# Edge pass of a graph network on one core: four items of six groups selected instead of four of twelve, with half of the one-hots made by ScalarE

## The chip, the cores and the metric

The kernel runs on one core of a Trainium2 chip. The metric is the device time of one execution in microseconds (us). The engines are TensorE (PE, with its weight loads listed as PEld), VectorE (DVE), ScalarE (ACT), GpSimd (POOL) and SyncE (SP). Three runs of the kernel before gave 12621.05, 12644.72 and 12648.49 us, so their median is 12644.72 us.

## The reference

Four graph layers run one after the other on 6250 nodes of 64 features, over 206250 edges sorted by destination. Only the first layer is touched by the change. Cut to what matters:

```python
h = jnp.maximum(_layernorm(x), 0.0)
e_in  = segment_softmax(edge_weight, dst, n)     # over the edges that arrive
e_out = segment_softmax(edge_weight, src, n)     # over the edges that leave
x = x + segment_sum(sqrt(e_in * e_out)[:, None] * h[src], dst, n)
# then: two attention layers (AGNN), a layer with 16 relation matrices, a layer with 32
```

For every edge the row `h[src]` must be fetched, multiplied by the edge's factor, and added to the row of its destination.

## The kernel before, in words

The kernel first sorts the edges into items of 128 edges each. All edges of an item belong to one block of 128 destination nodes. There are 1662 items, taken in 277 groups of six. Five passes then run over all groups: the edge pass (the first layer), two AGNN passes, and two plain passes (the relation layers). Only the edge pass is changed.

In the edge pass GpSimd gathers the source rows of an item from memory by one indirect DMA per item (L730), six per group, into a ring of six groups (`RING`). It may start on a group when the messages of the group six before are made (`msg_made`). VectorE then does for each group, which the code calls a turn: the one-hots of the destinations of the next group (L1214, `hot_d`), the messages of this group (L1284 to L1294, rows times factor), and the addition of the finished sums of the group two before (L1474). TensorE multiplies the messages by the one-hots, six products in float32 per group, 12 records in the trace (L1708).

A part of the items isn't gathered. For them the rows are picked out of a copy of the table that lies on the chip, by matrix products. The nodes of an item to be picked are spread over all partitions (`spread_nodes`, L1753 and L1754), four items at a time. For each of the 49 blocks of 128 nodes a one-hot of 128 x 512 in bfloat16 is made by comparing them with the block's node numbers (L1461, 'pick one-hot' below), and TensorE adds the block's rows to the four results: eight products for each pick one-hot, four of 128 columns (L1769) and four of 64 (L1770), in bfloat16. So four picked items, a batch, cost 49 pick one-hots and 392 products. A batch is spread over `WINDOW` = 12 turns, 4 or 5 pick one-hots a turn (`pick_cut`). At the end of a batch ScalarE copies the results out of PSUM (L870), and VectorE adds their three parts (L1465, L1467). Pick one-hots lie in a ring of eight (`HOTS`). In the kernel before there are 21 batches, so 84 items are picked, and 1578 are gathered.

The order of the work is written out by hand. `run_pass` calls each engine's steps in order for each turn, with an offset in groups, and every engine runs its own program; semaphores hold them together. Between the turns stand the steps of finished blocks of destinations (`blocks`): three short steps of ScalarE and four groups of short steps of VectorE every six turns. After the edge pass, GpSimd waits until the new table is stored, and goes on to the first AGNN pass.

Of the kernel before, what the change touches and what calls it, by code (L numbers as in the profile page):

```python
# [11 lines left out]
P = 128  # L12
ITEMS = 6
# [11 lines left out]
BEGUN = 12  # L25
WINDOW = 12
PICKED = 4
NORM_EPS = 1e-12
TINY = 2e-38
# [3 lines left out]
class Plan:  # L33


    def __init__(self, nodes, edges, rel_a, rel_b, bases):
# [35 lines left out]

        self.stride = WINDOW // PICKED
        self.first_pick = WINDOW + self.stride
        self.batches = (self.groups - self.first_pick) // WINDOW
        self.picks = self.batches * PICKED
        assert self.first_pick + self.stride * self.picks <= self.groups

    def pick_of(self, g):

        k, off = divmod(g - self.first_pick, self.stride)
        return k if off == 0 and 0 <= k < self.picks else None

# [29 lines left out]
def gnn_program(nc, x, src, dst, type_a, type_b, weight, beta, w_a, basis, coeff, w_self, bias, out):  # L113
# [19 lines left out]
    with ctx:  # L133
# [159 lines left out]
        WIDTH_P = PICKED * P  # L293
        HOTS = 8
        flat_hots = hot_t.rearrange("p s j e -> p (s j e)")
        pick_hots = [flat_hots[:, k * WIDTH_P:(k + 1) * WIDTH_P] for k in range(HOTS)]
        words = hot_score.rearrange("p s j n -> p (s j n)")
        digit_i = words[:, 0:2 * pl.picks].bitcast(I32)
        high_digit, low_digit = words[:, 256:256 + pl.picks], words[:, 384:384 + pl.picks]
        node_col = words[:, 512:512 + 2 * NB].bitcast(F32)  # L300
        ident_128 = words[:, 640:640 + P]
        assert 2 * pl.picks <= 256 and 2 * NB <= 128 and pl.picks <= 128
        pick_parts = kept[:, 0:PICKED * 3 * D].rearrange("p (k j q) -> p k j q", k=2, q=3 * D)
# [102 lines left out]
        digits_made, nodes_spread = sem("digits_made"), sem("nodes_spread")  # L406
        pick_hot_made, pick_hot_used = sem("pick_hot_made"), sem("pick_hot_used")
        picks_kept, picks_added = sem("picks_kept"), sem("picks_added")
# [337 lines left out]
        def _(act):  # L746
# [20 lines left out]
            def work(ps_):  # L767
# [93 lines left out]
                def idle(at):  # L861
                    pass

                def pick(at):
                    batch, u, _ = pick_cut(at)
                    if u == 0 and 0 < batch <= pl.batches:
                        act.wait_ge(pick_hot_used, batch * NB)
                        if batch > 1:
                            act.wait_ge(picks_added, 2 * (batch - 1))
                        nc.scalar.copy(pick_parts, p_picked).then_inc(picks_kept, 1)  # L870

                steps, blocks = [], {}
# [6 lines left out]
                steps += [(RING - 1, idle), (-2, idle)]  # L879
                if ps_.kind == EDGE:  # L880
                    steps.append((0, pick))
                if p == 0:
# [37 lines left out]
        def _(dve):  # L920
# [277 lines left out]
            def work(ps_):  # L1198
# [76 lines left out]
                def messages(at):  # L1275

                    if ps_.softmax:
                        dve.wait_ge(exp_made, done(e + at.g))
                        to, factor = msg[:, at.two, :, :], p_exp[:, at.two, :]
                    else:  # L1280
                        to, factor = msg_d[:, at.three, :, :], p_factor[:, at.three, :]
                        dve.wait_ge(half_gathered[at.slot], (ps_.gathers(at) + 1) * (16 * THREE))
                        dve.wait_ge(gathered[at.slot], ps_.landed(at))
                        v.tensor_copy(to[:, :, D], items(pdf[:, :, 2], at))  # L1284
                        dve.wait_ge(factor_kept, done(at.g))
                        k = pl.pick_of(at.g)
                        if k is not None:
                            v.tensor_tensor(to[:, 0:ITEMS - 1, 0:D], rows[:, at.slot, 0:ITEMS - 1, 0:D],
                                            factor[:, 0:ITEMS - 1].unsqueeze(2).to_broadcast([P, ITEMS - 1, D]), ALU.mult)
                            k = k % PICKED  # L1290
                            v.tensor_tensor(to[:, ITEMS - 1:ITEMS, 0:D], pick_rows[:, k // BANKED, k % BANKED:k % BANKED + 1, :],
                                            factor[:, ITEMS - 1:ITEMS].unsqueeze(2).to_broadcast([P, 1, D]), ALU.mult).then_inc(msg_made, 1)
                            return
                    v.tensor_tensor(to[:, :, 0:D], rows[:, at.slot, :, 0:D],  # L1294
                                    factor.unsqueeze(2).to_broadcast([P, ITEMS, D]), ALU.mult).then_inc(msg_made, 1)
# [156 lines left out]
                def pick(at):  # L1452

                    batch, u, cut = pick_cut(at)
                    for b in cut:
                        n = batch * NB + b
                        if b == 0:
                            dve.wait_ge(nodes_spread, batch + 1)
                        if n >= HOTS:
                            dve.wait_ge(pick_hot_used, n - HOTS + 1)  # L1460
                        v.tensor_scalar(pick_hots[n % HOTS], p_nodes[batch % 2], node_col[:, b:b + 1], None,  # L1461
                                        ALU.is_equal).then_inc(pick_hot_made, 1)
                    if u == 1 and 0 < batch <= pl.batches:
# [54 lines left out]
            v.tensor_tensor(pick_low, h_sb[:, :, :], pick_hm[:, :, D:2 * D], ALU.subtract)  # L1518
            v.tensor_scalar(node_col, iota[:, 0:NB], float(P), lane[:, 0:1], ALU.mult, ALU.add)
            v.tensor_scalar(ident_128, iota[:, 0:P], lane[:, 0:1], float(P), ALU.is_equal, ALU.mult)  # L1520
            link(v.memset(acc[:, :], 0.0))
            dve.wait_ge(bins_begun, 16)
            dve.wait_ge(bins_loaded_d, 16)
            picked = pdi[:, pl.first_pick * ITEMS + ITEMS - 1::pl.stride * ITEMS, 0][:, 0:pl.picks]
            link(v.tensor_scalar(digit_i, picked, 7, None, ALU.arith_shift_right))
            link(v.tensor_copy(high_digit, digit_i))
            link(v.tensor_scalar(digit_i, picked, 127, None, ALU.bitwise_and))
            v.tensor_copy(low_digit, digit_i).then_inc(digits_made, 1)
            for b in range(LOCAL_TURNS):
# [22 lines left out]
        def _(pe):  # L1552
# [92 lines left out]
            def work(ps_):  # L1645
# [101 lines left out]
                def spread_nodes(batch):  # L1747

                    if batch > 1:
                        pe.wait_ge(pick_hot_made, (batch - 1) * NB)  # L1750
                    for k in range(PICKED):
# [5 lines left out]
                def pick(at):  # L1757
                    batch, u, cut = pick_cut(at)
                    for b in cut:
                        n = batch * NB + b  # L1760
                        pe.wait_ge(pick_hot_made, n + 1)
                        if b == 0 and batch:
# [8 lines left out]
                        last.then_inc(pick_hot_used, 1)  # L1771
                    if u == WINDOW - 4 and batch + 1 < pl.batches:
                        spread_nodes(batch + 1)
# [10 lines left out]
                else:  # L1784
# [3 lines left out]
                    if ps_.kind == EDGE:  # L1788
                        pe.wait_ge(digits_made, 1)
                        spread_nodes(0)  # L1790
                        steps.append((0, pick))
                    run_pass(pe, steps, blocks=blocks, last=in_turn)
# [42 lines left out]
```

## Time and profile before

| What | Value |
|---|---|
| median of three runs | 12644.72 us |
| the profiled execution, its own time | 12623.37 us |
| its span | 12621.1 us |
| busy: GpSimd, VectorE, TensorE, ScalarE | 74%, 53%, 61%, 20% |
| mean granted clock of TensorE | 0.524 of full speed |
| edge pass, first to last gather begun | 2180.36 to 4155.82 us |

The page sums busy time over the whole span, in which passes with different limits follow each other. The stretch from 2180 to 4156 us is the edge pass. A granted clock of 0.50 is TensorE at 1.2 GHz, and 1.00 is 2.4 GHz; a number between them is a mean over a stretch in which it stood now at the one and now at the other.

### The profile page before, as it was taken

What the parts mean: (1) busy time and instruction counts of PE and PEld (TensorE: products, weight loads), DVE (VectorE), ACT (ScalarE), POOL (GpSimd) and SP (SyncE); (2) the same over time, 40 slices, a digit from 0 to 9 for tenths busy, and PEclk for the clock granted to TensorE, in tenths of its full rate; (3) what the DMA queues carried; (4) which work ended last, traced back from release to release, by engine and by line L of the source; (5) the groups of instructions that cost most, each with busy time, mean ns of one, the idle gap of its engine ahead of it and who ended that gap; (6) DMA issues with size and microseconds to landing.
All of it is one profiled execution on the core that took longest, in us unless ns stands there. A gap on an engine that the chain in (4) does not pass through costs nothing. (4 is left out here: it accounts for less than half of the span.)

```text
span 12621.1 us, 139938 instructions
## 1 busy us (share of the span) xinstructions
PE 7641.7 (61%) x43234; PEld 6487.3 (51%) x43308; DVE 6685.7 (53%) x14351; ACT 2518.4 (20%) x5840; POOL 9347.9 (74%) x9849
## 2 busy tenths in 40 slices
PE   8430000777776788888788888865555554444444
PEld 2230000666665677777788888863333343333333
DVE  6991000777776678888788888852222222222221
ACT  0000000000000455555455555530000000000000
POOL 5777777777777677777677777767777776777777
PEclk5555555666666555555555555555555555555555
DMA  1001000111111322222322222232222222111112
GB/s 37 5 6 20 5 5 24 33 28 28 28 28 36 45 55 55 55 55 55 49 62 66 66 66 66 65 48 50 51 50 50 50 52 43 27 27 27 27 27 26
DMA packets 427683, 504.42 MB, mean 40 GB/s; under 512 B 234528, under 2 KB 244384, under 8 KB 415040
## 3 DMA queue, kind: packets, MB, share of 16 engines
q0 software_dynamic: 314816, 276.83, 15.3%
q1 hardware_dynamic: 97874, 214.09, 5.0%
q8 instruction: 383, 6.28, 0.2%
q10 hardware_dynamic: 14316, 4.81, 0.2%
q14 instruction: 294, 2.41, 0.1%
HBM read 394.74 MB, written 94.54 MB: 39 GB/s over the span
## 5 line engine op out<-in xcount | busy, mean ns | idle before, releaser
L730 POOL DMA_INDIRECT Z<-table,pd x4902 | 4626.2, 944 | 1570.2 <-issue 1487.2
L1708 PE MATMUL ps<-Z 128*128 128x65 f32 x9972 | 2206.5, 404 | 2682.5 <-DMA Z<-table_b,pd 1198.3
L1708 PEld LDWEIGHTS ps<-Z 128*128 128x128 f32 x9972 | 2069.6, 313 | 2985.5 <-issue 2351.8
L1214 DVE TENSOR_TENSOR Z<-ps,pd 128x768 f32<-128x768 f32 x831 | 794.0, 956 | 2833.9 <-PE ps L1708 2822.4
L703 POOL DMA_INDIRECT bins_dst<-slot_d x1612 | 1581.7, 981 | 590.6 <-issue 488.7
L730 POOL DMA_INDIRECT Z<-table_a,pd x1662 | 1568.5, 944 | 554.0 <-issue 548.2
L730 POOL DMA_INDIRECT Z<-table_b,pd x1662 | 1568.1, 944 | 542.5 <-issue 508.0
L1691 PE MATMUL ps<-Z 128*128 128x65 f32 x6648 | 1525.7, 417 | 246.2 <-DVE Z L1294 237.3
L1657 PE MATMUL ps<-pay_d,hot 128*128 x6648 | 1555.5, 424 | 129.3 <-issue 104.9
L1691 PEld LDWEIGHTS ps<-Z 128*128 128x128 f32 x6648 | 1467.9, 331 | 315.9 <-issue 293.3
L1657 PEld LDWEIGHTS ps<-pay_d,hot 128*128 128x128 f32 x6648 | 1463.3, 330 | 243.9 <-issue 242.7
L1804 PE MATMUL ps<-ident,pd 128*128 128x128 f32 (+1 forms) x13 | 3.9, 441 | 1241.9 <-DMA pd<-bins_dst 1239.5
L1461 DVE TENSOR_SCALAR hot_t<-ps,hot_score 128x512 bf16<-128x512 f32 x1029 | 699.1, 742 | 0.0
L1769 PE MATMUL ps<-pay_d,hot_t 128*128 128x128 bf16 x4116 | 650.8, 281 | 8.3
L1804 PEld LDWEIGHTS ps<-ident,pd 128*128 128x128 f32 (+1 forms) x13 | 2.4, 225 | 1243.4 <-issue 1239.9
L1770 PE MATMUL ps<-pads,hot_t 128*128 128x64 bf16 x4116 | 635.5, 245 | 0.0
L1223 DVE TENSOR_TENSOR prod<-Z,ps 128x384 f32<-128x384 f32 x554 | 306.1, 552 | 561.7 <-DMA Z<-table,pd 545.9
L1769 PEld LDWEIGHTS ps<-pay_d,hot_t 128*128 128x128 bf16 x4116 | 576.5, 142 | 35.5 <-DVE hot_t L1461 19.2
L1515 DVE CAST pay_d<-Z 128x3136 bf16<-128x3136 f32 x1 | 3.4, 3419 | 1095.8 <-DMA slot_d<-pay_d 1095.8
L1211 DVE TENSOR_TENSOR Z<-ps,pd 128x768 f32<-128x768 f32 x554 | 527.6, 952 | 56.5 <-PE ps L1691 55.8
L1241 DVE TENSOR_TENSOR hot_score<-Z,ps 128x768 bf16<-128x768 f32 x554 | 528.4, 954 | 19.1
L1246 DVE TENSOR_REDUCE ps<-ps 128x6 f32<-128x768 f32 x554 | 531.0, 958 | 0.0
(310 smaller groups left out, 10354.5 us busy)
## 6 DMA issues: line engine op xcount, KB each, us to landing
pay_d<-locals_ SPq DMA_DIRECT2D x92, 1152.0 KB
Z<-table,pd POOLq DMA_INDIRECT x4902
table_b<-pay_d SPq DMA_DIRECT2D x192, 256.0 KB, 2.4
Z<-table_a,pd POOLq DMA_INDIRECT x1662
Z<-table_b,pd POOLq DMA_INDIRECT x1662
bins_dst<-slot_d POOLq DMA_INDIRECT x1612, 2.1
table_a<-kept SPq DMA_DIRECT2D x94, 256.0 KB
slot_d<-pay_d SPq DMA_DIRECT2D x62, 91.0 KB, 1.9
```

Source lines behind the costliest of these rows:

```text
L703: nc.gpsimd.indirect_dma_start(bins_dst, bass.IndirectOffsetOnAxis(ap=slot_d[0:LANES, s, c, FIELDS:FIELDS + 1], axis=0), slot_d[0:LANES, s ...
L730: nc.gpsimd.indirect_dma_start(rows[:, at.slot, j, 0:width], None, ps_.table, bass.IndirectOffsetOnAxis(ap=pdi[:, g * ITEMS + j, ps_.colum ...
L1211: v.tensor_tensor(hot_f[:, at.three, :, :], every, nodes, ALU.is_equal).then_inc(hot_f_made, 1)
L1214: v.tensor_tensor(hot_d[:, at.three, :, :], every, nodes, ALU.is_equal).then_inc(hot_f_made, 1)
L1241: v.tensor_tensor(hot_score[:, at.two, :, :], hot_f[:, at.three, :, :], lifted[:, at.two, :].unsqueeze(2).to_broadcast([P, ITEMS, P]), ALU ...
L1246: v.reduce_max(gmax[:, at.two, :].rearrange("p (a j) -> p a j", a=2), p_v[:, :, 0:HALF * P].rearrange("p a (j e) -> p a j e", j=HALF), AX) ...
L1461: v.tensor_scalar(pick_hots[n % HOTS], p_nodes[batch % 2], node_col[:, b:b + 1], None, ALU.is_equal).then_inc(pick_hot_made, 1)
L1657: last = mm(p_row[:, at.two, j, :], hot_32[:, at.two, j, :], of_block, start=True, stop=True)
L1691: last = mm(to[:, bass.ds(offset_of(at, j), ROW)], hot_f[:, at.three, j, :], msg[:, at.two, j, :], start=False, stop=at.g > 1 or j == ITEM ...
L1708: last = mm(p_pair[:, at.three, bass.ds(offset_of(at, j), ROW)], hot_d[:, at.three, j, :], given, start=False, stop=j == ITEMS - 1)
L1769: mm(to[:, 0:2 * D], of_edges, pick_hm[:, b, :], start=False, stop=False)
L1770: last = mm(to[:, 2 * D:3 * D], of_edges, pick_low[:, b, :], start=False, stop=b == NB - 1 and k % BANKED == BANKED - 1)
```

## The change

A batch of four picked items is now spread over six turns instead of twelve. The first, second, fourth and fifth group of each six (`PICK_AT`) get their last item from it. This makes 44 batches: 176 items are picked and 1486 gathered. A turn has 8 or 9 pick one-hots. Those with an even number are made by VectorE as before, those with an odd number by ScalarE in two instructions, the absolute value of the difference of node numbers (into `far`) and then max(0, 1 - that). ScalarE reads the spread nodes from a copy in SBUF that it makes once for each batch (`keep_nodes`). The ring of pick one-hots keeps its eight places. On TensorE the step `pick` stands ahead of `sums_per_node` in each turn. The wait of `spread_nodes` for the one-hots of an earlier batch is dropped. The message of a picked item now waits for its batch's additions (`picks_added`), which VectorE itself has made a turn before.

```diff
-WINDOW = 12
+WINDOW = 6
 PICKED = 4
+PICK_AT = (0, 1, 3, 4)
...
-        self.stride = WINDOW // PICKED
-        self.first_pick = WINDOW + self.stride
+        self.first_pick = WINDOW + 2
...
+        kept_nodes = [flat_32[:, k * WIDTH_P:(k + 1) * WIDTH_P] for k in range(2)]
+        far = [flat_32[:, k * WIDTH_P // 2:(k + 1) * WIDTH_P // 2].bitcast(BF16) for k in (4, 5)]
...
+                def keep_nodes(batch):
+
+                    act.wait_ge(nodes_spread, batch + 1)
+                    nc.scalar.copy(kept_nodes[batch % 2], p_nodes[batch % 2]).then_inc(nodes_kept, 1)
+
                 def pick(at):
-                    batch, u, _ = pick_cut(at)
+                    batch, u, cut = pick_cut(at)
                     if u == 0 and 0 < batch <= pl.batches:
                         act.wait_ge(pick_hot_used, batch * NB)
                         if batch > 1:
                             act.wait_ge(picks_added, 2 * (batch - 1))
                         nc.scalar.copy(pick_parts, p_picked).then_inc(picks_kept, 1)
+                    for b in cut:
+                        n = batch * NB + b
+                        if n % 2 == 0:
+                            continue
+                        if b < 2:
+                            act.wait_ge(nodes_kept, batch + 1)
+                        nc.scalar.activation(far[n // 2 % 2], kept_nodes[batch % 2], ACT.Abs, bias=less_node[:, b:b + 1]).then_inc(far_made, 1)
+                        act.wait_ge(far_made, n // 2 + 1)
+                        if n >= HOTS:
+                            act.wait_ge(pick_hot_used, n - HOTS + 1)
+                        nc.scalar.activation(pick_hots[n % HOTS], far[n // 2 % 2], ACT.Relu, bias=ones[:, 0:1],
+                                             scale=-1.0).then_inc(pick_hot_made[1], 1)
+                    if u == WINDOW - 1 and batch + 1 < pl.batches:
+                        keep_nodes(batch + 1)
...
+                            dve.wait_ge(picks_added, 2 * (k // PICKED + 1))
                             k = k % PICKED
...
                     for b in cut:
                         n = batch * NB + b
-                        if b == 0:
-                            dve.wait_ge(nodes_spread, batch + 1)
+                        if n % 2:
+                            continue
+                        if b < 2:
+                            dve.wait_ge(nodes_kept, batch + 1)
...
                 def spread_nodes(batch):
 
-                    if batch > 1:
-                        pe.wait_ge(pick_hot_made, (batch - 1) * NB)
...
-                        pe.wait_ge(pick_hot_made, n + 1)
+                        pe.wait_ge(pick_hot_made[n % 2], n // 2 + 1)
...
-                    if u == WINDOW - 4 and batch + 1 < pl.batches:
+                    if u == WINDOW - 2 and batch + 1 < pl.batches:
                         spread_nodes(batch + 1)
...
-                        steps.append((0, pick))
+                        steps.insert(0, (0, pick))
```

On TensorE before, at the end of a group's sums in the edge pass: L1708 is a product of the sums, L1769 and L1770 are the products of the picks.

```order
L1708 MATMUL ps<-Z 128x65
L1708 ISA
L1708 MATMUL ps<-Z 128x65
L1769 MATMUL ps<-pay_d,hot_t 128x128
L1770 MATMUL ps<-pads,hot_t 128x64
L1769 MATMUL ps<-pay_d,hot_t 128x128
L1770 MATMUL ps<-pads,hot_t 128x64
L1769 MATMUL ps<-pay_d,hot_t 128x128
```

On TensorE after, in the fifth turn of a batch: L1798 and L1799 are the products of the picks, L1782 and L1783 spread the nodes of the next batch, L1709 opens the group's accumulator, L1739 is the first product of its sums. (The new kernel has more lines ahead, so the same statements have higher numbers.)

```order
L1799 MATMUL ps<-pads,hot_t 128x64
L1782 MATMUL ps<-hot_score 128x128
L1783 MATMUL ps<-ident_b,hot_score 128x128
L1782 MATMUL ps<-hot_score 128x128
L1783 MATMUL ps<-ident_b,hot_score 128x128
L1782 MATMUL ps<-hot_score 128x128
L1783 MATMUL ps<-ident_b,hot_score 128x128
L1782 MATMUL ps<-hot_score 128x128
L1783 MATMUL ps<-ident_b,hot_score 128x128
L458 TENSOR_LOAD packs
L1709 MATMUL ps<-zeros_b 128x390
L1739 MATMUL ps<-Z 128x65
```

Before, the picks of a turn stood behind its sums. Now its picks, twice as many, and the spreading stand ahead of them.

On ScalarE before, around the end of a batch: L817, L812, L833 and L843 are the steps of a finished block, L870 is the copy of the picked rows.

```order
L817 ACTIVATE Z<-Z 128x1
L812 ACTIVATE Z<-Z 128x64
L833 ACTIVATE Z<-Z,eps 128x1
L812 ACTIVATE Z<-Z 128x64
L843 ACTIVATE Z<-Z 128x1
L870 COPY kept<-ps 128x768
L817 ACTIVATE Z<-Z 128x1
L812 ACTIVATE Z<-Z 128x64
```

On ScalarE after, at the same place: L885 and L889 are the two instructions of an odd pick one-hot, the COPY of 128x512 (L870) keeps the nodes of the next batch, the COPY of 128x768 (L878) takes the picked rows.

```order
L885 ACTIVATE hot<-hot,hot_score 128x512
L889 ACTIVATE hot_t<-hot,ones 128x512
L885 ACTIVATE hot<-hot,hot_score 128x512
L889 ACTIVATE hot_t<-hot,ones 128x512
L885 ACTIVATE hot<-hot,hot_score 128x512
L889 ACTIVATE hot_t<-hot,ones 128x512
L870 COPY hot<-ps 128x512
L878 COPY kept<-ps 128x768
L885 ACTIVATE hot<-hot,hot_score 128x512
L889 ACTIVATE hot_t<-hot,ones 128x512
```

Before, ScalarE had only the short steps of blocks and one copy in twelve turns. Now four or five pairs of instructions stand in every turn, and the copy of the picked rows stands between the last pair of a batch and the first of the next.

## Rows read from the trace of the kernel before

**Rows 1.** Timeline of GpSimd: start, duration, line, idle before and its releaser.

```profile
2180.36 0.97 POOL L730 DMA_INDIRECT Z<-table,pd  x1 [4.02 <-DMA pd<-bins_dst]
...
4155.82 0.94 POOL L730 DMA_INDIRECT Z<-table,pd  x1 [1.64 <-DMA Z<-table,pd]
...
4181.95 0.94 POOL L730 DMA_INDIRECT Z<-table,pd  x1 [25.19 <-DMA table<-Z]
```

**Rows 2.** Waits from 2500 to 3500 us: total, times, longest.

```profile
POOL Z L730 <- issue: 244.1, 801, 0.3
...
DVE Z L1284 <- DMA Z<-table,pd: 225.8, 129, 3.1
```

**Rows 3.** Groups by line and shape, 2500 to 3500 us: busy, mean ns; idle before.

```profile
L730 POOL DMA_INDIRECT Z<-table,pd x801 | 756.2, 944 | 244.1 <-issue 244.1
L1461 DVE TENSOR_SCALAR hot_t<-ps,hot_score 128x512 bf16<-128x512 f32 x576 | 391.3, 742 | 0.0
...
L1288 DVE TENSOR_TENSOR Z<-Z,ps 128x320 f32<-128x320 f32 x47 | 22.5, 478 | 0.0
...
L870 ACT COPY kept<-ps 128x768 f32<-128x768 f32 x12 | 9.6, 798 | 102.5 <-PE ps L1770 102.5
...
L1467 DVE TENSOR_TENSOR kept<-kept 128x256 f32<-128x256 f32 x12 | 5.1, 425 | 0.4
```

**Rows 4.** Stretches: length, busy PE, PEld, DVE, ACT, POOL; granted clock; DMA share; GB/s.

```profile
2500.00:3000.00 500.00, 378.37 (x3268) 335.07 (x3269) 379.00 (x840) 21.57 (x90) 377.88 (x401) 0.63 0.16 28
3000.00:3500.00 500.00, 373.28 (x3295) 330.41 (x3294) 379.19 (x844) 21.02 (x87) 378.08 (x401) 0.65 0.16 28
4300.00:8300.00 4000.00, 3482.90 (x19624) 3223.71 (x19624) 3254.01 (x7815) 2142.78 (x4806) 2995.31 (x3175) 0.50 0.28 60
```

**Rows 5.** Timeline of TensorE in a turn at a granted clock of 0.50.

```profile
3003.16 0.50 PE L1678 MATMUL ps<-zeros_b 1*128 1x390 bf16 x1
3004.38 2.82 PE L1708 MATMUL ps<-Z 128*128 128x65 f32 x12 [0.71 <-DVE Z L1291]
3006.99 0.31 PE L1769 MATMUL ps<-pay_d,hot_t 128*128 128x128 bf16 x1
...
3007.17 0.29 PE L1769 MATMUL ps<-pay_d,hot_t 128*128 128x128 bf16 x1
...
3007.81 0.29 PE L1769 MATMUL ps<-pay_d,hot_t 128*128 128x128 bf16 x1
```

**Rows 6.** Timeline of TensorE in a turn at a granted clock of 1.00.

```profile
3025.59 1.55 PE L1708 MATMUL ps<-Z 128*128 128x65 f32 x12
3026.98 0.22 PE L1769 MATMUL ps<-pay_d,hot_t 128*128 128x128 bf16 x1
...
3027.23 0.22 PE L1769 MATMUL ps<-pay_d,hot_t 128*128 128x128 bf16 x1
```

**Rows 7.** Stretches of one microsecond: length, busy TensorE, granted clock, DMA share, GB/s.

```profile
3022.00:3023.00 1.00, 1.00 (x15) 0.50 0.23 33
...
3025.00:3026.00 1.00, 1.00 (x10) 1.00 0.17 33
...
3030.00:3031.00 1.00, 0.00 (x0) 1.00 0.19 33
...
3032.00:3033.00 1.00, 0.05 (x1) 0.50 0.19 33
```

**Rows 8.** Timeline of ScalarE at the start of the first AGNN pass.

```profile
4182.72 0.92 ACT L772 ACTIVATE Z<-pay_d,less_lane 128x768 bf16<-128x768 bf16 x1
4183.67 0.94 ACT L777 ACTIVATE hot_t<-Z,ones 128x768 bf16<-128x768 bf16 x1
4184.51 0.92 ACT L782 ACTIVATE hot<-Z,ones 128x768 f32<-128x768 bf16 x1
```

**Rows 9.** Groups of ScalarE by line and shape, whole span.

```profile
L858 ACT COPY pay_d<-ps 128x512 f32<-128x512 f32 x192 | 112.3, 585 | 1282.6 <-PE ps L1726 1123.1 <-remote 159.1
```

More of the change, by code:

```diff
@@ L71, in __init__ @@
         self.ends_last = range(self.blocks - 2, self.blocks)
-        self.stride = WINDOW // PICKED
-        self.first_pick = WINDOW + self.stride
+        self.first_pick = WINDOW + 2
         self.batches = (self.groups - self.first_pick) // WINDOW
         self.picks = self.batches * PICKED
-        assert self.first_pick + self.stride * self.picks <= self.groups
     def pick_of(self, g):
-        k, off = divmod(g - self.first_pick, self.stride)
-        return k if off == 0 and 0 <= k < self.picks else None
+        batch, off = divmod(g - self.first_pick, WINDOW)
+        return batch * PICKED + PICK_AT.index(off) if off in PICK_AT and 0 <= batch < self.batches else None
     def whole_by(self, r):
@@ L294, in gnn_program @@
         HOTS = 8
+        flat_32 = hot_32.rearrange("p s j n -> p (s j n)")
+        kept_nodes = [flat_32[:, k * WIDTH_P:(k + 1) * WIDTH_P] for k in range(2)]
+        far = [flat_32[:, k * WIDTH_P // 2:(k + 1) * WIDTH_P // 2].bitcast(BF16) for k in (4, 5)]
         flat_hots = hot_t.rearrange("p s j e -> p (s j e)")
@@ L298, in gnn_program @@
         digit_i = words[:, 0:2 * pl.picks].bitcast(I32)
[L299 to L302, printed above, removed]
+        high_digit, low_digit = words[:, 384:384 + pl.picks], words[:, 576:576 + pl.picks]
+        node_col, less_node = (words[:, k:k + 2 * NB].bitcast(F32) for k in (768, 896))
+        ident_128 = words[:, 1024:1024 + P]
+        assert pl.picks <= 192 and 2 * NB <= 128
         pick_parts = kept[:, 0:PICKED * 3 * D].rearrange("p (k j q) -> p k j q", k=2, q=3 * D)
@@ L406, in gnn_program @@
         digits_made, nodes_spread = sem("digits_made"), sem("nodes_spread")
-        pick_hot_made, pick_hot_used = sem("pick_hot_made"), sem("pick_hot_used")
+        pick_hot_made, pick_hot_used = (sem("pick_hot_made_v"), sem("pick_hot_made_s")), sem("pick_hot_used")
+        far_made, nodes_kept = sem("far_made"), sem("nodes_kept")
         picks_kept, picks_added = sem("picks_kept"), sem("picks_added")
@@ L880, in work @@
                 if ps_.kind == EDGE:
+                    act.wait_ge(local_stored, LOCAL_STORES)
+                    keep_nodes(0)
                     steps.append((0, pick))
@@ L1461, in pick @@
                         v.tensor_scalar(pick_hots[n % HOTS], p_nodes[batch % 2], node_col[:, b:b + 1], None,
-                                        ALU.is_equal).then_inc(pick_hot_made, 1)
+                                        ALU.is_equal).then_inc(pick_hot_made[0], 1)
                     if u == 1 and 0 < batch <= pl.batches:
@@ L1519, in _ @@
             v.tensor_scalar(node_col, iota[:, 0:NB], float(P), lane[:, 0:1], ALU.mult, ALU.add)
+            v.tensor_scalar(less_node, iota[:, 0:NB], -float(P), lane[:, 0:1], ALU.mult, ALU.subtract)
             v.tensor_scalar(ident_128, iota[:, 0:P], lane[:, 0:1], float(P), ALU.is_equal, ALU.mult)
@@ L1523, in _ @@
             dve.wait_ge(bins_loaded_d, 16)
[L1524 to L1528, printed above, removed]
+            first = pl.first_pick * ITEMS + ITEMS - 1
+            picked = pdi[:, first:first + pl.batches * WINDOW * ITEMS, 0].rearrange(
+                "p (m h r s) -> p m h r s", h=2, r=WINDOW // 2, s=ITEMS)[:, :, :, 0:2, 0]
+            digits = [d.rearrange("p (m h r) -> p m h r", h=2, r=2) for d in (digit_i, high_digit, low_digit)]
+            link(v.tensor_scalar(digits[0], picked, 7, None, ALU.arith_shift_right))
+            link(v.tensor_copy(digits[1], digits[0]))
+            link(v.tensor_scalar(digits[0], picked, 127, None, ALU.bitwise_and))
+            v.tensor_copy(digits[2], digits[0]).then_inc(digits_made, 1)
             for b in range(LOCAL_TURNS):
```

## The prediction, made before the changed kernel was run

> **What bounds the kernel now.** I began with the timeline of GpSimd, because the change takes gathers away. Its first gather of the edge pass starts at 2180.36 us, the last at 4155.82 us, and the next pass starts at 4181.95 us, held by the store of the new table [rows 1]. So the pass is 1975.5 us of gathers and a tail of 26.1 us. The waits come second. Between 2500 and 3500 us GpSimd waited for nothing but its own issue, 801 times and 0.3 us at most, while VectorE waited 225.8 us for gathered rows to land [rows 2]. A gather takes (756.2 + 244.1) / 801 = 1.249 us from start to start [rows 3]. 68 gathers in 12 groups make 84.9 us, or 7.08 us a turn. GpSimd is the bound, and the others follow it.
>
> The stretches come third, to see how much room the others have. Over 1000 us, 141.3 turns, VectorE is busy 379.00 + 379.19 us, 5.37 us a turn. TensorE is busy 75%, at a granted clock of 0.63 and 0.65, which lies between its two levels. ScalarE is busy 42.6 us in all, 0.30 us a turn [rows 4].
>
> **What is removed.** 176 items are picked instead of 84, so GpSimd issues 92 gathers less: 92 x 1.249 = 114.9 us, if nothing else becomes late. A batch of six turns then has 32 gathers, 39.96 us, or 6.66 us a turn. The 13 turns behind the last batch keep six gathers, 7.49 us. The tail of 26.1 us keeps its work. The last pick is done 13 turns ahead of the end, so the loads that SyncE starts for the next pass behind it have some 90 us, and I cost them at nothing. Every other engine must now do its turn in 6.66 us. That is what the rest of the sum is about.
>
> **VectorE.** It makes the same number of pick one-hots a turn as before, 49 in 12 turns, since the odd ones of twice as many have gone to ScalarE. It gains the additions behind a batch twice as often, about 2 x 0.425 us, which is 0.07 us a turn more. The divided message stands in 8 turns of 12 instead of 4, at most another 0.48 us each, 0.16 us a turn [rows 3]. That makes 5.37 + 0.23 = 5.6 us of 6.66. It had 1.6 us a turn of waiting for gathers (225.8 / 141.3), and 1.0 us is left. The new wait for picks_added is for its own work of a turn earlier, so nothing stands behind it. The wait for nodes_kept replaces a wait for the same nodes, 0.6 us later. Cost nothing, and if the cover goes, the additions and divided messages cost 0.23 us x 264 turns = 61 us.
>
> **ScalarE.** The trace of before has no instruction like its new ones in this pass, so I take them from the first AGNN pass, where the same two functions follow each other in the same way at 768 columns. The second starts 0.95 us after the first (4182.72 to 4183.67), and the next 0.84 us later [rows 8]. A copy of 768 columns takes 0.798 us and one of 512 takes 0.585 us, so 256 columns are worth 0.21 us [rows 3, 9]. An odd pick one-hot is then 0.74 + 0.63 = 1.37 us. The bounds: 1.17 us, if both cost no more than the copy of 512; 1.55 us, if neither overlaps the next (0.72 + 0.73 us) and a wait of 0.1 us comes with them. I take 1.37, which is from the nearest rows.
>
> A batch has 24.5 of them, 33.6 us. To these come the copy of nodes, 0.6 us, the copy of picked rows, 0.8 us, and the steps of blocks, 1.4 us (0.30 x 6 less half a copy). At the end of a batch ScalarE waits until TensorE has used the last one-hot, 0.64 us (below). The sum is 37.0 us of 39.96, or 93%. At 1.17 it is 32.1, at 1.55 it is 41.4. The waits of the block steps for VectorE stand in the same queue ahead of one-hots, at three turns of six. VectorE's turn is 5.6 us and ScalarE's 5.5, so I expect these waits to be short. This is the tightest place besides the next.
>
> **TensorE.** At a granted clock of 0.50 the four pairs of one pick one-hot take 0.64 us (3007.17 to 3007.81), the sums 2.61 us (3004.38 to 3006.99), and opening the accumulator 0.50 us [rows 5]. At 1.00 the sums take 1.39 us and three pairs 0.25, so four take 0.33 us [rows 6]. A turn has 49 / 6 = 8.17 pick one-hots. The spreading (8 products of 128 columns) and the two bank openings of a batch add 0.31 us a turn at the lower clock. So a turn is 5.23 + 2.61 + 0.50 + 0.31 = 8.65 us at the lower clock, and 2.70 + 1.39 + 0.40 = 4.5 us at the higher. The demand of 6.66 us lies between. With a share s of the time at the higher clock TensorE does (1 - s) / 8.65 + s / 4.5 turns a microsecond, so it needs s = 0.32. Today the mean of 0.64 is s = 0.28, with only half the picks.
>
> Which way will the clock go? It rose to 1.00 at 3025 us after TensorE had run without a pause through a turn's picks, and it was back at 0.50 at 3032 us after two microseconds without work [rows 7]. With the change the picks of a turn are twice as long, and when TensorE is late it has no pauses at all. Both push the share up, well above 0.32; the lateness corrects itself. Against it stands the AGNN stretch: there TensorE was busy 3482.90 of 4000 us and stood at 0.50 throughout [rows 4]. Its work there is mostly float32 products like the sums. I take the picks' behaviour, since picks will be 60% of a turn's time (5.23 of 8.65 us).
>
> The Trainium skill, TensorE: Matmul & The Clock Gate, section "What's actually happening", says that "the default state is throttled, and activity releases the throttle". By that rule alone a busier TensorE would have 4.5 us a turn. The AGNN row disagrees with it as a rule for every kind of work: busy at 87%, and 8.65 us a turn by its clock.
>
> What lies between the engines: sums now stand behind the picks, and so behind ScalarE's last odd one-hot. VectorE needs the sums of a turn two turns later, 13.3 us. ScalarE's four odd ones take 5.5 us, the last pick 0.64 and the sums 3.1 us, 9.3 us in all. So this hides, even at the lower clock. A late turn is also borne by the ring of gathers: GpSimd may be six groups ahead, 40 us, of which landing, messages and everything up to the next pass take no more than 26 us.
>
> **The sum.** 12623.4 us, the profiled execution's own time, less 114.9 us is 12508.5 us. This execution lies 21.3 us under the median of the runs, 12644.7. From the median the same sum is 12529.8 us, and I forecast 12530 us.
>
> **Rivals.** (A) The clock's share stays at 0.28. Then a turn is 6.87 us, 264 turns lose 0.21 x 264 = 55 us, and the time is 12585 us. For it: the share today. Against it: twice the picks.
>
> (B) ScalarE is the bound, an odd one-hot at 1.55 us. Then a batch is 41.4 us, 44 batches lose 1.4 x 44 = 63 us, and the time is 12593 us. It would be no gain at all from 1.60 us on ((42.7 - 3.4) / 24.5, with 42.7 us as six turns of the length that equals before). For it: 93% leaves little for waits at the borders of batches, where the ring of eight runs empty. Against it: GpSimd bears two turns of lateness, so only the mean counts.
>
> (C) Slower: the clock falls instead. TensorE's picks wait for ScalarE one by one, pauses come into them, and the picks no longer lift the clock. The place is every turn's row of picks. Before, a turn was on the mean 7.11 us if the 13 last are set apart ((1975.5 - 97.4) / 264), so it decides from s = 0.23 down. At s = 0.15 a turn is 7.60 us, and the time is 12644.7 + 0.49 x 264 = 12773 us; at s = 0 it is 13050 us. For it: the AGNN row at 0.50, and 0.23 is close to today's 0.28. Against it: a late TensorE finds its one-hots ready, and then runs picks in one piece.
>
> (D) The change doesn't shorten the pass: the gathers taken away weren't on the path. Then it is 12645 us. Against it stands the wait table, in which GpSimd waits for nothing.
>
> **How the numbers follow.** The forecast gets 0.69, A 0.10, B 0.07, C 0.12, D 0.02. The range from 12500 us (the low run of before, 12621, less 118) to 12610 us (A and B with the spread of the runs) leaves out C, D and little else. A measurement of this kernel can tell about 0.2%, 25 us. Faster by more: the forecast and nine tenths of A and B, 0.84. Within: 0.04, the rest of those and D. Slower: C, 0.12.
>
> **What would show it.** Right: the last gather of the pass starts near 4041 us, GpSimd waits for almost nothing but issue, its turn is 6.66 us; ScalarE is busy near 88% to 93% and an odd one-hot takes 1.37 us; the granted clock in the pass is above 0.66. Wrong by A or C: GpSimd waits for VectorE's messages, VectorE for TensorE's sums, and the granted clock is 0.64 or less. Wrong by B: TensorE waits for ScalarE's one-hots longer than in the copies at the border of a batch, and GpSimd waits too.

## The result, and the profile after

The changed kernel ran in 12505.59, 12532.10, 12533.64 and 12535.08 us, a median of 12532.87 us, and the kernel before in 12621.05 to 12648.49 us, a median of 12644.65 us over four runs. The ratio is 0.9907, with a 95% interval of 0.9895 to 0.9918: 0.9% faster, 112 us. The forecast was 12530 us. Executions of one kernel fall on two levels some 26 us apart (here 12505.59 against 12532.10 to 12535.08 us), so a difference is read between executions on the same level.

The profiled execution after took 12505.59 us by its own time, 117.8 us less than the profiled one of before. Where the time went stands in the timeline of GpSimd, the view of [rows 1].

```profile
2179.55 0.97 POOL L733 DMA_INDIRECT Z<-table,pd  x1 [3.94 <-DMA pd<-bins_dst]
...
4043.01 0.94 POOL L733 DMA_INDIRECT Z<-table,pd  x1 [1.67 <-DMA Z<-table,pd]
4068.82 0.94 POOL L733 DMA_INDIRECT Z<-table,pd  x1 [24.87 <-DMA table<-Z]
```

The gathers of the edge pass last 1863.5 us instead of 1975.5, which is 112.0 us less. The tail to the next pass is 25.8 us instead of 26.1. The other 5 us of the difference lie in front of the pass (0.8 us) and behind it, 3.3 us in the first AGNN pass and at most 2.3 us in any other. The waits from 2500 to 3500 us, the view of [rows 2]:

```profile
POOL Z L733 <- issue: 243.8, 800, 0.3
DVE Z L1308 <- DMA Z<-table,pd: 164.2, 128, 3.4
PEld ps L1798 <- DVE hot_t L1488: 136.2, 99, 4.2
PE ps L1798 <- DVE hot_t L1488: 121.6, 91, 4.1
ACT Z L815 <- DVE Z L1362: 42.1, 25, 3.2
...
ACT Z L820 <- DVE Z L1392: 21.9, 22, 2.1
ACT Z L815 <- DVE Z L1409: 15.5, 21, 1.9
ACT kept L878 <- PE ps L1799: 14.5, 13, 2.1
```

GpSimd still waits for nothing but its own issue: 800 gathers in the same 1000 us as 801 before. Since a batch of six turns has 32 of them, 150 turns pass instead of 141. VectorE still waits for gathered rows, 1.1 us a turn instead of 1.6. What TensorE waits for has changed: one-hots now, 122 us for VectorE's and 29 us for ScalarE's, where it was messages before (197.3 + 38.7 = 236 us). ScalarE waits 79.5 us for VectorE's block steps, where it waited 866 us for them before (three rows, of which one is shown). Nobody on the path waits for either. The rows of before:

```profile
ACT Z L817 <- DVE Z L1367: 553.7, 24, 28.0
...
PE ps L1708 <- DVE Z L1294: 197.3, 94, 3.6
```

The stretches, the view of [rows 4]:

```profile
2500.00:3000.00 500.00, 413.76 (x5977) 372.14 (x5974) 409.72 (x937) 440.84 (x726) 378.36 (x400) 0.90 0.14 29
3000.00:3500.00 500.00, 410.55 (x6001) 369.38 (x5999) 408.00 (x926) 442.57 (x726) 378.12 (x400) 0.91 0.14 29
```

VectorE is busy 817.7 us in 150 turns, 5.45 us a turn. ScalarE has risen from 4% to 88%. TensorE does 1.8 times as many matmul records and is busy 82% instead of 75%, because its granted clock went from 0.64 to 0.905. That is a share of 0.81 of the time at 2.4 GHz instead of 0.28. The groups by line and shape, the view of [rows 3], show the two instructions of an odd one-hot:

```profile
L889 ACT ACTIVATE hot_t<-hot,ones 128x512 bf16<-128x512 bf16 x613 | 442.4, 722 | 19.8
L885 ACT ACTIVATE hot<-hot,hot_score 128x512 bf16<-128x512 f32 x613 | 433.4, 707 | 0.0
L1488 DVE TENSOR_SCALAR hot_t<-ps,hot_score 128x512 bf16<-128x512 f32 x612 | 416.0, 742 | 0.9 <-PE ps L1799 0.9
```

and the timeline of ScalarE, the view of [rows 8], shows how they follow each other:

```profile
3000.05 0.71 ACT L885 ACTIVATE hot<-hot,hot_score 128x512 bf16<-128x512 f32 x1
3000.78 0.72 ACT L889 ACTIVATE hot_t<-hot,ones 128x512 bf16<-128x512 bf16 x1
3001.41 0.71 ACT L885 ACTIVATE hot<-hot,hot_score 128x512 bf16<-128x512 f32 x1
```

From one pair to the next it is 1.37 us (median over the pass 1.367), of which 0.73 us lie between the first and the second. The Trainium skill, ScalarE: Activation LUTs, section "What ACT_TABLE_LOAD costs", gives about 280 ns + 0.833 ns a column for an activation with a bias of one value for each partition. That is 706 ns at 512 columns by an estimate from it. The rows have 707 ns for the first of the two and 722 ns for the second, so the trace agrees to about 2%.

### The profile page after: what moved, and what is told of

It is laid out like the page before. It is cut to its first block, busy times and chain, and to the rows that moved or that the text cites. A ratio compares the mean times of both kernels' runs of the same rounds, so it can differ in the third digit from the quotient of the medians.

```text
span 12503.8 us, 161893 instructions
## 1 busy us (share of the span) xinstructions
PE 7724.6 (62%) x52480; PEld 6571.9 (53%) x52554; DVE 6734.9 (54%) x14539; ACT 3994.8 (32%) x8063; POOL 9264.3 (74%) x9757
## 4 chain that ended last, share of the span: by engine, by line
POOL 69%; issue 23%; DVE 3%; PE 3%; DMA 1%; DVEq 0%; ACT 0%; SPq 0%; POOLq 0%; ACTq 0%
POOL Z L733 60%; POOL bins_dst L706 8%; DVE pd L1192 2%; PE ps L1643 1%; PE ps L1641 1%; PE ps L1642 1%; DVE ps L1187 1%; DMA Z<-table,pd 0%; PE ps L1722 0%; PE ps L1757 0%; DMA Z<-table_a,pd 0%; PE ps L1599 0%; PE ps L1688 0%; DMA Z<-table_b,pd 0%; DMA bins_dst<-slot_d 0%
## 5 line engine op out<-in xcount | busy, mean ns | idle before, releaser
L1739 PE MATMUL ps<-Z 128*128 128x65 f32 x9972 | 1993.8, 375 | 2195.9 <-DMA Z<-table_b,pd 1197.0
L1739 PEld LDWEIGHTS ps<-Z 128*128 128x128 f32 x9972 | 1866.6, 285 | 2458.1 <-issue 2395.0
L1238 DVE TENSOR_TENSOR Z<-ps,pd 128x768 f32<-128x768 f32 x831 | 794.1, 956 | 2837.3 <-PE ps L1739 2825.5
L1722 PE MATMUL ps<-Z 128*128 128x65 f32 x6648 | 1524.9, 417 | 237.9 <-DVE Z L1319 227.2
L1722 PEld LDWEIGHTS ps<-Z 128*128 128x128 f32 x6648 | 1467.7, 331 | 305.9 <-issue 285.6
L1798 PE MATMUL ps<-pay_d,hot_t 128*128 128x128 bf16 x8624 | 936.3, 236 | 263.3 <-DVE hot_t L1488 204.8
L1798 PEld LDWEIGHTS ps<-pay_d,hot_t 128*128 128x128 bf16 x8624 | 854.7, 109 | 327.1 <-DVE hot_t L1488 230.4
L1799 PE MATMUL ps<-pads,hot_t 128*128 128x64 bf16 x8624 | 919.2, 206 | 0.0
L1799 PEld LDWEIGHTS ps<-pads,hot_t 128*128 128x128 bf16 x8624 | 821.1, 105 | 0.0
L889 ACT ACTIVATE hot_t<-hot,ones 128x512 bf16<-128x512 bf16 x1078 | 778.0, 722 | 34.9
L885 ACT ACTIVATE hot<-hot,hot_score 128x512 bf16<-128x512 f32 x1078 | 762.1, 707 | 0.0
L790 ACT ACTIVATE ps<-shifted,lift 128x6 f32<-128x6 f32 x554 | 148.8, 269 | 1712.5 <-DVE shifted L1297 1703.7
```

Of the source, the lines that this page charges most:

```text
L885: nc.scalar.activation(far[n // 2 % 2], kept_nodes[batch % 2], ACT.Abs, bias=less_node[:, b:b + 1]).then_inc(far_made, 1)
L889: nc.scalar.activation(pick_hots[n % HOTS], far[n // 2 % 2], ACT.Relu, bias=ones[:, 0:1], scale=-1.0).then_inc(pick_hot_made[1], 1)
L1238: v.tensor_tensor(hot_d[:, at.three, :, :], every, nodes, ALU.is_equal).then_inc(hot_f_made, 1)
L1722: last = mm(to[:, bass.ds(offset_of(at, j), ROW)], hot_f[:, at.three, j, :], msg[:, at.two, j, :], start=False, stop=at.g > 1 or j == ITEM ...
L1739: last = mm(p_pair[:, at.three, bass.ds(offset_of(at, j), ROW)], hot_d[:, at.three, j, :], given, start=False, stop=j == ITEMS - 1)
L1798: mm(to[:, 0:2 * D], of_edges, pick_hm[:, b, :], start=False, stop=False)
```

## The experiments

Three questions were open. Is it the number of gathers alone that carries the gain? How close were the other engines to taking over? And what holds TensorE's clock up? My theory: GpSimd's gathers are the path, each engine counts by its mean over a batch, and the picks hold the clock. The rivals: the order on TensorE does it, or a part of the gain is VectorE's relief, or the higher clock is a lucky place between pauses. All ratios below are against the kernel before, run beside each experiment. It had medians of 12618.50 to 12621.16 us there, and the changed kernel, run beside the two experiments on TensorE's load, had 12508.56 us. Differences to the changed kernel are taken from that.

**The order on TensorE undone.**

```diff
-                        steps.insert(0, (0, pick))
+                        steps.append((0, pick))
```

> The changed kernel with TensorE's old order in a turn: the group's sums, then its picks. Theory (GpSimd's gathers are the bound; the other engines only have to stay under 6.66 us a turn): nothing changes, 12533 us within 0.2%, the granted clock in the pass stays near 0.9. Rival (the new order is what lifts the clock or hides the late one-hots): with the share of the higher clock back at 0.28 a turn is 6.87 us and the time 12585 us or more, with GpSimd waiting for messages.

Measured: 12508.67 us, ratio 0.9912 (0.9895 to 0.9929), the same as the changed kernel. The granted clock between 2500 and 3500 us was 0.88, where the changed kernel had 0.905. So the order carries none of the time, and of the clock at most 0.02 to 0.03. What it moves is who TensorE waits for: now the sums wait for VectorE's messages instead of the picks for its one-hots.

```profile
PE ps L1739 <- DVE Z L1316: 77.4, 68, 2.8
...
PE ps L1739 <- DVE Z L1319: 60.7, 34, 3.8
```

**The batch over twelve turns again, all else kept.**

```diff
-WINDOW = 6
-PICK_AT = (0, 1, 3, 4)
+WINDOW = 12
+PICK_AT = (0, 1, 6, 7)
```

> The changed kernel with a batch spread over twelve turns again, so 84 items are picked and 1578 gathered as before; the order on TensorE, ScalarE's half of the one-hots and the copies of nodes are as in the changed kernel. Theory (the gain is 1.249 us for each gather that is no longer issued): 12645 us, as before, within 0.2%, although VectorE has less to do. Rival (part of the gain comes from VectorE's relief or from TensorE's order): faster than before by up to 115 us. For the clock: if the picks' amount lifts it, it is near 0.64 here; if the order of picks and sums lifts it, near 0.9.

Measured: 12621.23 us, ratio 1.0002 (0.9992 to 1.0011). The gathers of the pass last 1975.9 us. ScalarE's half of the one-hots took VectorE from 758 to 574 us busy in 1000, and it is worth nothing without fewer gathers. In the row of that stretch (length, busy PE, PEld, DVE, ACT, POOL, clock):

```profile
2500.00:3500.00 1000.00, 795.13 (x6573) 700.90 (x6571) 573.74 (x1399) 429.77 (x761) 756.19 (x800) 0.57 0.15 28
```

The clock is 0.57, below the 0.64 of before, although TensorE does the same work. So the new order and the split of the one-hots over two engines don't lift the clock; with four one-hots a turn the two together even lower it a little. Between this kernel and the changed one it is the amount of picks in a turn that lifts it.

**All one-hots by VectorE.** ScalarE's loop over `cut` is taken out, and:

```diff
-                        if n % 2:
-                            continue
...
-                        pe.wait_ge(pick_hot_made[n % 2], n // 2 + 1)
+                        pe.wait_ge(pick_hot_made[0], n + 1)
```

> The changed kernel with every one-hot made by VectorE, none by ScalarE. Theory: VectorE's turn is 5.6 us and 4.08 more one-hots at 0.68 us from start to start, 8.4 us; 264 turns lose 1.7 us each against 6.66, 12990 us, VectorE busy above 95% in the pass, and the clock falls since TensorE waits for one-hots one by one. Rival (something else than one-hots holds the turn, such as TensorE): 12533 us to 12700 us.

Measured: 12849.01 us, ratio 1.0183 (1.0166 to 1.0200), 340 us behind the changed kernel where 457 were expected (12990 against 12533 us). VectorE is the bound:

```profile
2500.00:3500.00 1000.00, 809.50 (x9917) 652.09 (x9916) 989.00 (x2047) 56.94 (x188) 624.21 (x663) 0.88 0.12 24
```

663 gathers are 124.3 turns of 8.04 us. I had put it at 8.4, since I had started from my upper 5.6 us for VectorE's turn instead of the 5.45 that the profile after shows; of the rest, 0.2 us, I don't know the cause. The waits hold two more answers:

```profile
PEld ps L1784 <- DVE hot_t L1474: 232.4, 648, 1.8
...
POOL Z L733 <- issue: 164.5, 539, 0.3
...
POOL Z L733 <- DVE Z L1304: 128.3, 83, 3.2
POOL Z L733 <- DVE Z L1307: 83.4, 41, 3.0
```

Here GpSimd does wait for messages, which is what a lost bound looks like. And TensorE's weight loads waited 648 times for a one-hot in 1000 us, while the clock was 0.88. The products themselves paused for them only 79 times, 59.7 us in all. A sharper case comes below, with one copy more on ScalarE: there the products pause 275 times for ScalarE's one-hots, at a clock of 0.94. Waits of this kind don't bring the clock back to 0.64 or below: this takes the mechanism from my slower rival, and my own expectation that the clock would fall here was wrong too.

**The bound taken away.** The fourth gather of groups 6 to 270 isn't issued (265 gathers), and the semaphore counts are less by as much. The sums then use whatever rows lie in that place, so this kernel leaves a part of the result out.

```diff
                     for j in range(gathers):
+                        if ps_.kind == EDGE and left_out(g) and j == THREE:
+                            continue
```

> The changed kernel without the fourth gather of each group from group 6 to group 270, 265 gathers; the products use the rows that lie there, so this part of the result is left out. It takes the bound away and shows the next one. Theory (ScalarE is next, 37.0 us a batch with its waits, against 32.5 us of gathers): 44 batches gain 3.0 us each, 12400 us. Rival (GpSimd is the bound far below this, the others have room): 331 us less, 12200 us. Rival (the other engines hold 6.66 us already): 12533 us.

Measured: 12316.61 us, ratio 0.9761 (0.9744 to 0.9777). This is 192 us less than the changed kernel, between my 132 (12400 against 12533 us) and the 331 of gathers alone. ScalarE has become the bound, with VectorE and TensorE at 88% and 87%:

```profile
2500.00:3500.00 1000.00, 867.73 (x13278) 762.33 (x13275) 883.77 (x2063) 967.91 (x1605) 678.62 (x719) 0.97 0.14 27
```

ScalarE's 1078 odd one-hots last 1589.6 us here, from the first to the last. That is 1.475 us each and 36.1 us a batch, not 37.0. 44 batches of 39.96 - 36.1 = 3.8 us are 169 us; the gathers of the pass got shorter by 193.3 us (1863.5 to 1670.2). I come back to the missing 24 us below.

**More work for ScalarE.** One copy, and then two, ahead of each odd one-hot:

```diff
+                        nc.scalar.copy(spare_out[0], ones[:, 0:112])
                         nc.scalar.activation(far[n // 2 % 2], kept_nodes[batch % 2], ACT.Abs, ...
```

> The changed kernel with one more copy of 112 columns on ScalarE ahead of each odd one-hot, about 0.19 us from start to start. Theory (37.0 us a batch of 39.96 as predicted): 24.5 x 0.19 = 4.7 us more make 41.6 us, ScalarE becomes the bound by 1.7 us a batch, 12533 + 74 = 12607 us. Rival (the waits in my 37.0 us overlap with work, so that only the 35.3 us count that ScalarE is busy in a batch after the change): 40.0 us, nothing or up to 10 us lost, 12540 us.

> The changed kernel with two such copies ahead of each odd one-hot, about 0.38 us more. Theory: 24.5 x 1.75 + 3.4 = 46.3 us a batch, 6.3 us over 39.96, 44 times: 12810 us. Rival (busy time alone): 35.3 + 9.3 = 44.6 us, 4.7 us over, 12740 us. From one copy to two both expect 4.7 us a batch, 205 us.

Measured: 12517.48 us (ratio 0.9919, 0.9902 to 0.9936) with one, and 12716.63 us (1.0079, 1.0062 to 1.0096) with two. That is +9 and +208 us against the changed kernel. The stretch with one copy, then TensorE's longest wait in it and the whole of ScalarE's waits for others:

```profile
2500.00:3500.00 1000.00, 805.27 (x11790) 705.20 (x11788) 796.99 (x1834) 971.42 (x2028) 756.20 (x801) 0.94 0.15 29
```

```profile
PE ps L1800 <- ACT hot_t L891: 169.8, 275, 0.7
...
ACT kept L879 <- PE ps L1801: 5.7, 12, 0.5
```

With one copy ScalarE is the slower engine. Its 1078 odd one-hots last 1789.5 us, 40.7 us a batch against GpSimd's 39.96, and its waits for VectorE's block steps are gone. The same count gives 45.3 us a batch with two copies. So 36.1, 40.7 and 45.3 us lie on one line, 4.6 us for each copy, which is 24.5 x 0.19. With one copy ScalarE falls behind by 44 x 0.7 = 31 us, and GpSimd's gathers last only 7 us longer; with two it is 44 x 5.3 = 233 us, and they last 209 us longer. In all three experiments 24 us of lateness don't appear, and vector_only has them too (264 x 1.38 = 364 us by its turn, 340 lost). They are what the ring of six groups lends: GpSimd runs ahead, and the last 13 turns, which have no picks, pay it back. The rows show it. When ScalarE's last odd one-hot starts, in turn 263, GpSimd gathers group 264 in the changed kernel, with 87.2 us to go to its last gather. In the three kernels with a late ScalarE it gathers group 269, as far ahead as the ring allows, with 55 to 56 us to go. (The group follows from the number of gathers started by then; no kernel here has another length of ring.) Neither of my expectations for one copy was right. The loss was that of the rival (busy time alone), the reason was mine (ScalarE over the limit), and the loan made the two look alike. For two copies I expected 12810 us and the rival 12740, at 46.3 and 44.6 us a batch. The measured 45.3 lies between, and the loan brings the time under both.

**More work for TensorE.** Six, then twelve more float32 products of zeros into each turn's sums of the edge pass (the changed kernel ran beside them, see above). The edit with six; with twelve it has `ITEMS * 2`:

```diff
+                    for j in range(ITEMS * 1 if ps_.scaled else 0):
+                        mm(p_pair[:, at.three, 0:ROW], hot_d[:, at.three, j % ITEMS, :], zeros[:, 0:ROW], start=False, stop=False)
```

> The changed kernel itself, beside the next two on the same chip: 12505 to 12535 us.

> The changed kernel with six more float32 products of zeros in each turn's sums of the edge pass, so a turn's sums are twice as long: 1.39 us more at the higher clock, 2.61 us at the lower. Theory (the picks hold the clock up, a turn of TensorE was 4.5 us at the higher clock, and a late TensorE loses its pauses): 5.9 us of 6.66, within 0.2% of the changed kernel, the granted clock at 0.9 or above. Rival (the higher clock is a lucky place between pauses and falls when float32 products have half of the time): a turn at the lower clock is 11.3 us, at a share of 0.28 about 9 us, 600 us slower.

> The same with twelve more products of zeros: 4.5 + 2.8 = 7.3 us a turn at the higher clock, so TensorE becomes the bound: 264 x 0.6 = 170 us slower than the changed kernel with the clock at 1.00 throughout, and the 13 last turns hide theirs. Rival (the clock falls with this much float32 work, as in the AGNN pass, where it stood at 0.50): 13.9 us a turn at the lower clock, up to 1900 us slower.

Measured: 12507.05 us with six (ratio 0.9911, 0.9894 to 0.9927), nothing lost; 12674.66 us with twelve (1.0043, 1.0027 to 1.0060), 166 us behind the changed kernel where I expected 170. The stretch with six, then with twelve, and for twelve the float32 products by line:

```profile
2500.00:3500.00 1000.00, 945.16 (x13806) 878.47 (x13805) 818.79 (x1864) 884.70 (x1453) 755.89 (x802) 0.98 0.16 29
```

```profile
2500.00:3500.00 1000.00, 1000.00 (x14118) 956.08 (x14114) 722.63 (x1687) 794.51 (x1311) 681.95 (x723) 1.00 0.14 27
```

```profile
L1738 PE MATMUL ps<-zeros,Z 128*128 128x65 f32 x3262 | 393.2, 277 | 0.0
...
L1741 PE MATMUL ps<-Z 128*128 128x65 f32 x1620 | 203.0, 275 | 0.0
```

With twelve TensorE is busy without a pause, at a granted clock of 1.00 (2.4 GHz), 7.38 us a turn (723 gathers are 135.6 turns). The float32 products, the added ones and the sums, take 596 of the 1000 us. So the higher clock isn't a lucky place, and it isn't the picks alone that hold it: the more TensorE is pressed here, with float32 products too, the higher it is granted, 0.905, 0.98 and 1.00. The limit is where the sum for the higher clock puts it, 4.5 + 2.8 us, and again some 24 us of the 190 (264 x 0.72) are lent by the ring.

**More of the same.** Four items of five groups, 212 picked and 1450 gathered, and ScalarE makes four of nine one-hots.

```diff
-WINDOW = 6
-PICK_AT = (0, 1, 3, 4)
+WINDOW = 5
+PICK_AT = (0, 1, 2, 3)
...
+def by_scalar(n):
+    return n % 9 in (1, 3, 5, 7)
```

> An attempt at more of the same: four items of five groups picked, 212 in all and 1450 gathered, and four of nine one-hots by ScalarE instead of half. Gathers alone give 6.49 us a turn and 36 x 1.249 = 45 us less than the changed kernel, 12488 us. ScalarE has 21.8 x 1.37 + 3.2 = 33.1 us a batch of five turns, 6.6 us a turn; VectorE has 27.2 x 0.68 + 14.1 = 32.6 us, 6.5 us. Theory (each engine counts by its mean): ScalarE is the bound by a little, 12514 us. Rival (with three engines at their limit their waits for each other add up): 6.9 us a turn or more, 12590 us or slower.

Measured: 12467.61 us, ratio 0.9881 (0.9864 to 0.9897). It is the fastest kernel here that computes the whole result, 151 us under the kernel before and 41 us under the changed one (by the medians of two comparisons, in which the kernel before agreed within 3 us). The gathers last 1820.0 us, 43.5 us less, and 36 x 1.249 = 45.0 was the price of the gathers alone. The stretch, and GpSimd's waits from 2300 to 3900 us:

```profile
2500.00:3500.00 1000.00, 893.28 (x14235) 795.82 (x14233) 954.02 (x2135) 954.03 (x1571) 756.60 (x799) 0.96 0.15 29
```

```profile
POOL Z L750 <- issue: 385.5, 1265, 0.3
POOL Z L750 <- DVE Z L1334: 3.7, 12, 0.3
```

VectorE and ScalarE are both at 95%, TensorE at 89%, and GpSimd still waits for next to nothing. That each engine counts by its mean held. That ScalarE would be the bound by a little, at 12514 us, did not: my 6.6 us a turn carried the known 0.8 us a batch too much, and the gathers are still the bound. The waits of three nearly full engines for each other didn't add up.

## Why the prediction came out, step by step

**The gathers.** 114.9 us were expected, the pass gave 112.0. Of the 3 us between them, 2.6 are waits beyond the usual pitch: 18 gathers had one, 9.4 us in all, where before 7 had 6.8 us. The gain follows the count in three kernels: none for none (window_12), 112 for 92, 155.5 for 128 (window_5: 1975.5 - 1820.0), where 92 and 128 gathers are worth 114.9 and 159.9 us. Rival D, that they weren't on the path, falls with that.

**VectorE.** 5.6 us a turn and 1.0 us of waiting were expected, and 5.45 and 1.1 came. The divided message was charged with a whole instruction of 0.48 us more, where it was only split: 478 + 213 ns in the rows after, for one of 544 ns.

**ScalarE.** 1.37 us for an odd one-hot was exact. The sum of 37.0 us a batch was too high: the runs show 36.1. The term that was mis-sized is what I set beside the one-hots, 3.4 us, and the runs leave 36.1 - 33.5 = 2.6. The wait for the last pick, which I put at 0.64 us, is 5.7 us in 24 batches when ScalarE is late, 0.24 us each. The other 0.4 us isn't traced to a row. The block waits, which I called short and left out of the sum, took 3.2 us a batch in the changed kernel (79.5 us in 25 batches). They cost nothing, because they are waits out of plenty: with more work on ScalarE they disappear. So rival B was further off than I said: with one copy an odd one-hot costs 1.37 + 0.19 = 1.56 us, B's own price, and the loss was 9 us, not 63. Its break-even of 1.60 us was too low as well. With the 2.6 us and the loan the same sum gives about 1.65 us, an estimate from these rows: (39.96 + (112 + 24) / 44 - 2.6) / 24.5.

**TensorE.** The share needed was 0.32, and 0.81 came. The direction was right, and the size was left open. Of the reason, more picks are shown (window_12 against the changed kernel), and so is more work of another kind (six_more, twelve_more); fewer pauses is not shown by itself. The rise and fall of [rows 7] were one case: in the same trace the clock also fell, from 1.00 to 0.50, at 3042 us, with TensorE busy without a pause from 3041 to 3045 us. Rival A is out: in no run with eight one-hots a turn was the clock below 0.86 (scalar_more_2, 3500 to 3900 us). Rival C named its mechanism, pauses between single picks, and scalar_more_1 showed 275 of those pauses at a clock of 0.94, vector_only its waits at 0.88. What it didn't test is a share under 0.23 in this pass, since no kernel had one with eight one-hots a turn. In the chosen argument one step misled: I read the AGNN stretch as a matter of float32 products. In twelve_more, float32 products take 596 of 1000 us, and the clock is 1.00. The AGNN stretch has 0.50 in the kernel after too, with 1574.50 of 1800 us busy. So a large share of float32 products doesn't by itself hold the clock down, with the reserve that the added ones are products of zeros. What does so in the AGNN pass was not tested and stays open. The Trainium skill, TensorE: Matmul & The Clock Gate, section "What's actually happening", says that activity releases the throttle. The rows 0.905, 0.98 and 1.00 of the edge pass agree with it; the AGNN row doesn't, and neither does window_12, which is busier than the kernel before (795 against 752 us) at a lower clock (0.57 against 0.64).

**Between the engines.** I expected that the sums behind the late odd one-hots would be hidden in two turns. sums_first confirms it: moving them changes nothing. The lateness that the ring bears was put at 40 - 26 = 14 us, which was too little: the runs show 24.

**The time.** The forecast was made from the median of before; the measured median is 2.9 us above it. From the profiled execution's own time the sum was 12508.5 us, and it took 12505.6. That the median came within 2.9 us is partly luck: beside the later experiments the same kernel had 12508.56 us, 21 us under the forecast. The gain doesn't hang on this: it was 111.8 us here and 112.6 us there (12621.16 - 12508.56).

## What to carry to other kernels

When one engine issues work at a fixed pace and waits for nothing, price a change by the count of what it issues, and check every other engine by its work over the whole period, not by its worst turn. A wait that appears on an engine below its limit says nothing yet: add a known amount of work to that engine and see whether the time or only the wait moves. A ring of buffers lends a fixed amount once, here 24 us, so an experiment near a limit must be large against it, or count the engine's own pace from its rows instead of the end time.

## What the runs showed of the hardware beyond that

The profiled execution of sums_first took 12532.91 us and that of the changed kernel 12505.59 us, and their pages differ in the busy time of the gathers, by group (busy us, mean ns; idle before). The first three rows are of the changed kernel, the next three of sums_first:

```profile
L733 POOL DMA_INDIRECT Z<-table,pd x4810 | 4542.5, 944 | 1536.9 <-issue 1461.4
...
L733 POOL DMA_INDIRECT Z<-table_a,pd x1662 | 1568.4, 944 | 552.8 <-issue 548.7
L733 POOL DMA_INDIRECT Z<-table_b,pd x1662 | 1568.1, 943 | 543.3 <-issue 505.3
```

```profile
L733 POOL DMA_INDIRECT Z<-table,pd x4810 | 4553.4, 947 | 1540.9 <-issue 1460.4
...
L733 POOL DMA_INDIRECT Z<-table_a,pd x1662 | 1573.0, 946 | 552.8 <-issue 548.8
L733 POOL DMA_INDIRECT Z<-table_b,pd x1662 | 1572.7, 946 | 540.1 <-issue 505.4
```

A gather took 2.8 ns more in the last two passes, which the order on TensorE doesn't touch, and all gathers of the first three passes took 10.9 us more. Over the 8134 gathers that is 20 us of the 27 that the two executions differ by. Why the pace differed isn't shown by anything here.

A gather's time hardly depends on VectorE here: it was 943 ns in the stretch in which VectorE was busy 989 of 1000 us (vector_only), 944 ns where it was busy 758 (the kernel before) and 947 ns where it was busy 818 (the changed kernel). And the granted clock of TensorE was 1.00 in twelve_more from 2500 to 3900 us.
